# Attention biases for four units at a time, queries stored in pairs, and the last batch's queries turned inside the attention

### What is the reference?

```python
def _L0_xattn_ref(x, cond, Wq, bq, Wkv, bkv, Wp, bp):
    q = (x @ Wq + bq).reshape(1, B * N, H, hd)
    k, v = heads(cond @ Wkv + bkv)                 # all batches as one sequence of 2048
    q, k = fq_sym(q * scale, -1), fq_sym(k, -1)    # 8-bit integers times a scale, per row of a head
    v = fq_sym(v, 2)                               # per feature
    attn = softmax(q @ k^T)
    attn = fq_unsigned(attn, -1)                   # round(attn / (max / 255)), clipped to 0..255, per row
    return (attn @ v) @ Wp + bp

x = layernorm(x + L0_attn(x))
x = layernorm(x + L0_xattn(x, ctx_2048, ...))
x = layernorm(x + L0_ffn(x))                       # and three more such blocks
```

### What was edited?

- The queries of two heads share 128 partitions, as the keys do; a score matmul reads 64 partitions, those of its head. Turns and evictions of the queries are halved.
- `front` projects the queries of batch 3 between the turns of the values, and its last step is their staging; their turn and eviction stand in `attend`, behind the first unit's scores.
- The maxima and biases are made for four units together, by three instructions; the score ring has eight units, the values follow eleven units behind. The last batch goes back to one unit at a time from its ninth unit on, and in its last four units makes the bias straight behind the second take.
- The expansion of the last unit is shared by GpSimd and ScalarE, and one normalisation moves behind the last `finish`.
- TensorE's attention loop over batches is unrolled, the others run over batches 1 and 2, with batch 3 written out. `mixture` turns its tokens before its bias columns.

```diff
             def queries_turned(i):
                 for t in range(2):
-                    for hh in range(2):
-                        act.wait_ge(s_qTp, 4 * i + 2 * t + hh + 1)
-                        nc.scalar.activation(qT[:, hh * (H // 2):(hh + 1) * (H // 2), i * S + t * P:i * S + (t + 1) * P],
-                                             sbank(2 + hh).rearrange("p (h k) -> p h k", h=H // 2), ACT.Copy).then_inc(s_qTs, 1)
+                    act.wait_ge(s_qTp, 2 * i + t + 1)
+                    nc.scalar.activation(qT[:, :, i * S + t * P:i * S + (t + 1) * P],
+                                         sbank(2 + t).rearrange("p (h k) -> p h k", h=H // 2), ACT.Copy).then_inc(s_qTs, 1)
...
             def turn_queries(i):
                 pe.wait_ge(s_qst, i + 1)
                 for t in range(2):
-                    for hh in range(2):
-                        if i or t:
-                            pe.wait_ge(s_qTs, 4 * i + 2 * t + hh - 1)
-                        elif hh == 0:
-                            pe.wait_ge(s_ret, NP * B)
-                            pe.wait_ge(s_oF, HG * B)
-                        for h in range(H // 2):
-                            last = nc.tensor.transpose(sbank(2 + hh)[:, h * P:(h + 1) * P], qst[:, t, hh * (H // 2) + h, :], identb[:, :])
-                        last.then_inc(s_qTp, 1)
+                    if i:
+                        pe.wait_ge(s_qTs, 2 * i + t - 1)
+                    elif t == 0:
+                        pe.wait_ge(s_ret, NP * B)
+                        pe.wait_ge(s_oF, HG * B)
+                    for hp in range(H // 2):
+                        last = nc.tensor.transpose(sbank(2 + t)[:, hp * P:(hp + 1) * P],
+                                                   qst[:, t, 2 * hp:2 * hp + 2, :].rearrange("p a e -> p (a e)"), identb[:, :])
+                    last.then_inc(s_qTp, 1)
...
-            for k in range(NV):
-                v_tiles(k)
+            v_tiles(0)
+            v_tiles(1)
+            query_x(3, pS[:, 0, :])
+            v_tiles(2)
+            v_tiles(3)
             queries_turned(2)
-            query_x(3, pS[:, 0, :])
-            queries_turned(3)
...
+            turn_values(0)
+            turn_values(1)
+            turn_query_x(3, pS[:, 0, :])
+            turn_values(2)
+            pe.wait_ge(s_qf, 3)
+            queries(3, pS[:, 1, :])
+            turn_values(3)
             turn_queries(2)
-            turn_query_x(3, pS[:, 0, :])
-            queries(3, pS[:, 1, :])
-            turn_queries(3)
...
+            largest_queries(2, normed=B - 1)
             round_queries()
             stage_queries(2)
+            take_queries(3, pS[:, 1, :])
+            largest_queries(3)
+            round_queries()
             dve.wait_ge(s_w, kvw["loaded"])
             for c in range(EC):
                 nc.vector.tensor_scalar(wp[:, c, :], wp[:, c, :], vmax[:, c:c + 1], None, ALU.mult)
-            take_queries(3, pS[:, 1, :])
-            largest_queries(3)
-            round_queries()
...
+    RS, Q = 8, 4
+    GROUPS = U // Q
+    SINGLE, PROMPT = U - 24, U - 4
+    LV = 11
...
+            for u in range(U - 2):
+                expand(B - 1, u)
+            norm.rsqrt(pool, G[0])
+            pool.wait_ge(s_tr[(U - 1) % R], 16 * uses(B - 1, U - 1) + 16)
+            pool.wait_ge(s_pv, U * B - R)
+            nc.gpsimd.tensor_copy(*half_unit(U - 1, 0)).then_inc(s_ex, 1)
+            norm.rsqrt(pool, G[1])
...
-                    last = nc.tensor.matmul(pS[:, half, n * 512:(n + 1) * 512], qT[:, h, bass.ds((2 * i + c) * P, P)],
-                                            kT[:, h // 2, k0:k0 + 512], start=True, stop=True)
+                    rows = slice(64 * (h % 2), 64 * (h % 2 + 1))
+                    last = nc.tensor.matmul(pS[:, half, n * 512:(n + 1) * 512], qT[rows, h // 2, bass.ds((2 * i + c) * P, P)],
+                                            kT[rows, h // 2, k0:k0 + 512], start=True, stop=True)
...
+            def turn_last_queries():
+                for t in range(2):
+                    for hp in range(H // 2):
+                        last = nc.tensor.transpose(pT[:, t, :].bitcast(BF16)[:, hp * P:(hp + 1) * P],
+                                                   qst[:, t, 2 * hp:2 * hp + 2, :].rearrange("p a e -> p (a e)"), identb[:, :])
+                    last.then_inc(s_qTp, 1)
             def batch(i, first=False):
                 for u in range(U):
                     scores(i, u, 0, first)
                     back(values, i, u, LV, first)
                     scores(i, u, 1, first)
+                    if first and u == 0:
+                        turn_last_queries()
+            def last_batch(i):
+                LEFT = 7
+                more = U - (LV - LEFT)
+                pe.wait_ge(s_qT, 2)
+                for u in range(U):
+                    scores(i, u, 0)
+                    v = u - LV + max(0, u - more)
+                    back(values, i, v + LV, LV, False)
+                    scores(i, u, 1)
+                    if u >= more:
+                        values(i, v + 1)
             batch(0, True)
-            with pe.Fori(1, B) as i:
+            for i in range(1, B - 1):
                 batch(i)
+            last_batch(B - 1)
...
-                if half == 0 and not (first and u < R):
-                    dve.wait_ge(s_pr, gu - R + 1)
+                if half == 0 and not (first and u < RS):
+                    dve.wait_ge(s_pr, gu - RS + 1)
                 nc.vector.tensor_scalar(sc[:, r, half * HK:(half + 1) * HK], pS[:, half, :], 1.0, None, ALU.mult, ALU.max,
                                         accum_out=mx[:, r, half:half + 1]).then_inc(s_mx, 1)
-            def maximum(i, u, first=False):
-                gu, r = U * i + u, u % R
-                dve.wait_ge(s_mx, 2 * gu + 2)
-                nc.vector.tensor_reduce(out=mx[:, r, 2:3], in_=mx[:, r, 0:2], axis=AX.X, op=ALU.max).then_inc(s_max, 1)
-            def bias(i, u, first=False):
-                gu, r = U * i + u, u % R
-                dve.wait_ge(s_max, gu + 1)
-                nc.vector.tensor_scalar(nb[:, r:r + 1], mx[:, r, 2:3], nsq[:, bass.ds(gu, 1)], LN255,
-                                        ALU.mult, ALU.add).then_inc(s_nb, 1)
+            def group(i, k):
+                return GROUPS * i + k, slice(Q * k % RS, Q * k % RS + Q)
+            def largest(i, k):
+                gg, s = group(i, k)
+                dve.wait_ge(s_mx, 2 * Q * gg + 2 * Q)
+                nc.vector.tensor_reduce(out=mq[:, s], in_=mx[:, s, :], axis=AX.X, op=ALU.max).then_inc(s_max, 1)
+            def scaled(i, k):
+                gg, s = group(i, k)
+                dve.wait_ge(s_max, gg + 1)
+                nc.vector.tensor_tensor(out=nb[:, s], in0=mq[:, s], in1=nsq[:, bass.ds(Q * gg, Q)], op=ALU.mult).then_inc(s_scl, 1)
+            def biases(i, k):
+                gg, s = group(i, k)
+                dve.wait_ge(s_scl, gg + 1)
+                nc.vector.tensor_scalar(nb[:, s], nb[:, s], LN255, None, ALU.add).then_inc(s_nb, 1)
+            def maximum(i, u):
+                r = u % RS
+                dve.wait_ge(s_mx, 2 * (U * i + u) + 2)
+                nc.vector.tensor_reduce(out=mq[:, r:r + 1], in_=mx[:, r, :], axis=AX.X, op=ALU.max).then_inc(s_max1, 1)
+            def bias(i, u):
+                gu, r = U * i + u, u % RS
+                dve.wait_ge(s_max1, u - SINGLE + 1)
+                nc.vector.tensor_scalar(nb[:, r:r + 1], mq[:, r:r + 1], nsq[:, bass.ds(gu, 1)], LN255,
+                                        ALU.mult, ALU.add).then_inc(s_nb1, 1)
...
-            def batch(i, first=False):
+            def before(f, i, k, first):
+                if k:
+                    f(i, k - 1)
+                elif not first:
+                    f(i - 1, GROUPS - 1)
+            def batch(i, first=False, single=U, prompt=U):
                 for u in range(U):
+                    k, n = u // Q, u % Q
                     take(i, u, 0, first)
-                    back(maximum, i, u, 1, first)
+                    if u <= single + 1:
+                        if n == 0:
+                            before(largest, i, k, first)
+                        if n == 1:
+                            before(biases, i, k, first)
+                    if single < u <= prompt:
+                        maximum(i, u - 1)
                     take(i, u, 1, first)
-                    back(bias, i, u, 1, first)
+                    if u <= single and n == 0:
+                        before(scaled, i, k, first)
+                    if single < u <= prompt:
+                        bias(i, u - 1)
+                    if u >= prompt:
+                        maximum(i, u)
+                        bias(i, u)
                     if u == LV + 1 and not first:
                         finish(i - 1, 1)
                     if u == LV + 1 + H:
                         finish(i, 0)
             batch(0, True)
```

(22 more changed lines are left out.)

### What did one profiled run look like?

One profiled execution on the slowest core, in us unless ns is written; L12 is line 12 of the kernel. 1 busy time (PEld: TensorE's weight loads), 2 busy tenths in 40 slices (PEclk: granted clock), 3 DMA queues, 4 the chain that ended last, 5 costly groups with the idle time before them and its releaser, 6 DMA issues. The chain is left out here.

```text
span 875.1 us, 15009 instructions
## 1 busy us (share of the span) xinstructions
PE 692.5 (79%) x5049; PEld 423.5 (48%) x5091; DVE 715.5 (82%) x1573; ACT 471.5 (54%) x576; POOL 325.3 (37%) x234
## 2 busy tenths in 40 slices
PE   5999998945767677666666777889999999799764
PEld 4677776644133333323332334656555656577542
DVE  1869678793999999989998999488777688878864
ACT  5143231443788888878887888322323232126653
POOL 4002122240477777767776777300000011222110
PEclk9999897986787978868888678999999999999987
DMA  7200000400455556545555555730000000000000
GB/s 200 89 26 1 1 1 1 120 1 0 78 106 108 104 102 110 104 91 107 107 98 97 103 105 106 208 118 1 0 1 0 1 0 1 1 1 1 1 24 25
DMA packets 153563, 51.42 MB, mean 59 GB/s; under 512 B 137662, under 2 KB 152602, under 8 KB 153498
## 3 DMA queue, kind: packets, MB, share of 16 engines
q1 hardware_dynamic: 152954, 50.11, 27.1%
q10 hardware_dynamic: 544, 0.52, 0.2%
HBM read 16.01 MB, written 1.05 MB: 19 GB/s over the span
## 5 line engine op out<-in xcount | busy, mean ns | idle before, releaser
L1297 DVE TENSOR_SCALAR_CACHE_REDUCE att_sc<-att_pS 128x1024 f32<-128x1024 f32 x256 | 310.1, 1215 | 5.6 <-ACT att_pr L1376 4.7
L1376 ACT ACTIVATE att_pr<-att_sc,att_nb,sq_all 128x2048 uint8<-128x2048 f32 x128 | 268.0, 2094 | 53.3 <-DVE att_nb L1309 53.3
L1197 POOL CAST att_pt<-att_pk 128x2048 bf16<-128x2048 uint8 x127 | 240.6, 1897 | 105.3 <-DMA att_pk<-att_pr 103.7
L1225 PE MATMUL att_pS<-kT,qT 128*128 128x512 bf16 x470 | 185.2, 477 | 100.0 <-DVE att_sc L1297 90.5
L1225 PEld LDWEIGHTS att_pS<-kT,qT 128*128 (+1 forms) x512 | 31.0, 101 | 183.3 <-issue 124.4
L1236 PEld LDWEIGHTS att_pO<-V,att_pt 128*128 128x128 bf16 x2048 | 75.9, 101 | 47.2 <-issue 28.6
L1497 POOL TENSOR_SCALAR rstd<-mv 128x2 f32<-128x2 f32 (+2 forms) x25 | 8.4, 337 | 213.4 <-DVE mv L1489 213.3
L1236 PE MATMUL att_pO<-V,att_pt 128*128 128x16 bf16 x2048 | 73.3, 172 | 2.1 <-POOL att_pt L1197 2.1
L1791 ACT ACTIVATE moe_h<-moe_pU,bcol 128x512 f32<-128x512 f32 x32 | 22.0, 688 | 93.0 <-PE moe_pU L1665 93.0
L1665 PE MATMUL moe_pU<-moe_xT,wup 128*128 128x512 f32 x128 | 60.6, 596 | 0.3 <-ACT moe_xT L1795 0.3
L1690 PE MATMUL moe_pE<-wdn,moe_hh 128*128 128x256 f32 x192 | 47.5, 392 | 3.7 <-DVE moe_xt L1883 3.7
(11 more groups left out here) (305 smaller groups left out, 1219.2 us busy)
## 6 DMA issues: line engine op xcount, KB each, us to landing
wdn<-in_ctx SPq DMA_DIRECT2D x4, 512.0 KB, 4.3
att_pk<-att_pr SPq DMA_TRANSPOSE x128, 3.1
ffn_wf<-in_L_ffn_w_gating SPq DMA_DIRECT2D x2, 1024.0 KB, 6.0
mem<-in_ctx SPq DMA_DIRECT2D x4, 512.0 KB, 9.3
ffn_wf<-in_L_ffn_w_linear SPq DMA_DIRECT2D x1, 1024.0 KB, 9.5
out<-X SPq DMA_DIRECT2D x4, 256.0 KB, 2.1
X<-in_x SPq DMA_DIRECT2D x1, 768.0 KB, 8.9
wup<-in_L_ffn_Wup SPq DMA_DIRECT2D x2, 384.0 KB
```

Source lines behind the costliest of these rows:

```text
L1197: nc.gpsimd.tensor_copy(pt[:, r, :].rearrange("p (j b q) -> p j b q", b=2, q=P), pk[:, r, :, :].bitcast(U8).rearrange("p j (q b) -> p j b ...
L1225: last = nc.tensor.matmul(pS[:, half, n * 512:(n + 1) * 512], qT[:, h, bass.ds((2 * i + c) * P, P)], kT[:, h // 2, k0:k0 + 512], start=Tru ...
L1297: nc.vector.tensor_scalar(sc[:, r, half * HK:(half + 1) * HK], pS[:, half, :], 1.0, None, ALU.mult, ALU.max, accum_out=mx[:, r, half:half ...
L1376: nc.scalar.activation(pr[:, r, :], sc[:, r, :], ACT.Exp, bias=nb[:, r:r + 1], scale=sq[:, bass.ds(gu, 1)], accum_out=den[:, c, h:h + 1]). ...
```

### How long did it take before?

| what | value |
|---|---|
| time, median of 3 runs (lowest, highest) | 881.44 us (881.31, 889.11) |
| the profiled execution: its own time, its span | 876.81 us, 875.1 us |
| VectorE, TensorE, ScalarE, GpSimd busy over the span | 82%, 79%, 54%, 37% |
| 256 takes of score halves (L1297) | 310.1 us, 1215 ns each |
| 128 exponentials (L1376) | 268.0 us, 2094 ns each |
| 128 small maxima (L1303), 128 small biases (L1309) | 150 ns each, 209 ns each |
| VectorE busy from 240 to 300 us | 59.97 of 60 us |
| VectorE busy from 200 to 220 us | 7.99 of 20 us |
| VectorE waiting for exponentials in the attention | 4.7 us in two waits |

### What happened to the run time?

Change in run time: +3.3%.

The changed kernel takes 918.29 us (median of 4 runs, 905.81 to 922.18) against 881.38 us before. Runs over 1.5% above the fastest of their kernel count as slow and are left out of every ratio here, so that a ratio is not the quotient of two medians: it is 1.033, with a 95% interval of 1.017 to 1.050. The forecast was 852 us. The time of one and the same program also varies: in the second set of runs the kernel before, unedited, took between 874.8 and 891.7 us, so a comparison of two profiled executions is told by stage. A "take" is VectorE's instruction that brings half a unit's scores out of PSUM.

What follows compares the result with a forecast made beforehand. VectorE was taken to bound the attention. Gains of 12 (unit pace), 3 (score ring), 11 (end of front stage) and 3 us (attention's end) summed to 29 us, so 852 us, range 845 to 861.

Steps and rivals of the forecast that it cites:

- Three small instructions for four units cost about 0.28 us: VectorE in the attention: maximum and bias for four units cost about 0.28 us instead of 0.6 to 0.8.
- TensorE has room in the attention: Front stage's turns and evictions, about 5 us at the barrier, go into the attention; part of the about 11 us gain.
- 12 us from the pace of the units: VectorE in the attention: near 0.11 us saved per unit, some 104 of 128 units in groups, about 12 us.
- 3 us from the deeper score ring: Attention: the eight-deep score ring may swallow some of VectorE's 4.7 us waiting on exponentials, 3 us.
- 11 us from the end of the front stage: Front stage's end: VectorE runs on without its 7.27 us gap, turns and evictions move into the attention; about 11 us.
- 3 us at the attention's end: Attention's end: last exponential 2 us sooner, last expansion of 2.05 us halved, against a normalisation behind; about 3 us.
- The way to the slower side that was named: Attention: VectorE waits 1.2 us in each of 32 groups for the score ring, 38 us, giving 890; slower by over 1%: 0.02.

### Why was the prediction wrong?

The main cause of the slowdown: with four units in one instruction, two small instructions of VectorE per group of four stood waiting until GpSimd's running cast of 1.89 us was over. They took 1181 and 838 ns on average instead of about 160, 26 times each, and VectorE, busy for 39 of every 40 us, had no idle time to hide it in. Of these 52 instructions 42 took more than 0.2 us, and each of the 42 ended within 0.03 us of the end of a cast. With only their operands moved to PSUM they took 167 and 158 ns, the attention, from VectorE's first take of scores to its last, shrank from 366.0 to 326.7 us (325.9 in the kernel before), and the kernel ran at 883.7 us instead of 918.3.

The second cause: TensorE's granted clock fell to 0.50, that is 1.2 GHz, for the whole attention, because each score matmul covers 64 partitions instead of 128. With matmuls over 128 partitions (scores summed over two heads) and nothing else altered the clock was 0.66 to 0.86 there, and the takes shrank by 13.0 us; with the waits for the casts already gone they shrank by 17.6 us (326.7 to 309.1). The same matmuls put alone into the kernel before brought the clock down to 0.50 as well. A score matmul of the same 512 columns took 616 ns on average, and 477 in the kernel before. At that clock a unit (one head and one tile of tokens) needs about 2.5 us of TensorE, more than the 2.34 us that VectorE would need.

With both gone the kernel took 855.6 us, 3.0% less than before. In the profiled executions it reached the experts, the stage behind the attention, 31.7 us earlier than the kernel before, where 29 us were forecast in all, and lost 15.2 us of that behind them. Point by point:

- *Three small instructions for four units cost about 0.28 us.* This is the step that failed. Together they lasted 155 + 1181 + 838 ns, 2.2 us a group, because the forecast carried over the durations of one-element forms and asked nothing about GpSimd. The one-element bias takes 203 to 215 ns in all 128 places of the kernel before, under running casts too, and does not show the wait. The trace before did show it elsewhere. In the timeline of the front stage one and the same instruction on 32 elements takes 0.98 us under a GpSimd instruction, and 0.18 us without one:

```profile
192.23 1.27 POOL L377 TENSOR_TENSOR X<-X,rows 128x512 f32<-128x512 f32 x1
192.56 0.98 DVE L919 TENSOR_SCALAR fr_qmax<-fr_qmax 128x32 f32<-128x32 f32 x1
...
206.69 0.18 DVE L919 TENSOR_SCALAR fr_qmax<-fr_qmax 128x32 f32<-128x32 f32 x1
```

  GpSimd ends at 193.50, VectorE at 193.54. The Trainium skill has the rule, in "SBUF — State Buffer", section "Who interferes with whom": VectorE's second pair of SBUF ports is also GpSimd's, it is locked for a whole instruction, and a tensor_tensor with both inputs in SBUF or a tensor_scalar in a two-port mode needs it. The traces agree: the waits end within 0.04 us of the end of GpSimd's instruction, and vanish when one input or none is in SBUF. That the sum, a tensor_scalar, ran in a two-port mode is inferred: no record shows the mode.
- *TensorE has room in the attention*, said of the query turns moved there. Wrong for this kernel: the forecast counted the shorter turns and evictions of the paired queries and put nothing for their score matmuls over 64 partitions. With these and without the waits for casts TensorE was busy for 38.11 us of a stretch of 40, where before it was 29.21. The Trainium skill, "TensorE: Matmul & The Clock Gate", "What's actually happening", has activity release the throttle; here the clock stayed at 0.50 in that busy stretch, so the measurement decides.
- *12 us from the pace of the units and 3 us from the deeper score ring.* The mechanism was right: without the two costs a unit took 2.34 us, where about 2.36 was forecast, and the takes lasted 309.1 us instead of 325.9, 16.8 us less. The two terms were not told apart.
- *11 us from the end of the front stage*, whose last projection moved forward. Right: the first take starts at 204.4 instead of 216.8 us, 12.4 us sooner.
- *3 us at the attention's end*, with the last expansion shared. Too high: from the last take to the experts were 17.2 us before, 16.6 after and 15.2 with both costs removed.
- *The way to the slower side that was named*, VectorE waiting for bursts of exponentials, did not occur: its waits for ScalarE, 4.7 us before, are gone from the profile after.

Not settled: 13.0 us of the 40.1 between the profiled executions lie behind the attention. There TensorE's clock stood at 0.83 to 0.85 in three of eleven stretches of 30 us after, where before it was 1.00 in most. From the experts on, the six kernels profiled took 315.2 (before, and 128-partition scores), 328.2 (after, and the paired queries alone), 330.4 (both costs removed) and 334.4 us (the group's maxima in PSUM), so neither cost alone decides it. Executions of one program differ by as much: the kernel before took 874.8 to 891.7 us over all its runs, with the profiled one at 876.8, and the changed kernel 905.8 to 922.2, with the profiled one at 917.0. That the change causes the 13.0 us is not shown.

### What carries over to other kernels?

Before small operations on VectorE are merged into one, look at what GpSimd runs at that moment, and price the merged form by a row of the same shape and operands that stands under a GpSimd instruction, not by its one-element cousin; an unusually long small instruction that ends with a GpSimd instruction points to a wait. Operands moved to PSUM, where a bank is free, let it pass here. And when matmuls are cut to fewer partitions, check the granted clock of the stretch first: here the columns stayed as many, and the clock fell from a mean of 0.81 to 0.50.

### What did the runs show of the hardware?

- VectorE's tensor_tensor and tensor_scalar of four elements, with their inputs in SBUF, waited up to 1.7 us for a GpSimd cast without any semaphore between them; with inputs moved to PSUM (167 and 158 ns) they did not, nor did one-element tensor_scalar forms (209 ns) and a tensor_reduce from eight to four elements (155 ns).
- TensorE's granted clock went from 0.94 (200 to 205 us) to 0.50 when the 64-partition score matmuls began, and stayed at 0.50 until they ended, at 32 to 39 us of busy time in 40; with 128 partitions and the same columns it was 0.66 to 0.89 in stretches of 25 and 40 us.
